# Field-pair attention tower on one core: five chunks of 424 columns a step in place of six of 352, and other fillers at the end

## What was changed

A step is cut into five chunks. In even steps they are 424 columns wide but for the last, of 416; in odd steps the first is of 416 and the others of 424. Ten chunks of a pair of steps fill five ring slots: the middle slot holds the last chunk of the even step and the first of the odd one, and one ReLU empties it into both steps' `fm`. So ReLUs per pair of steps fall from six to five, and PE signals each chunk instead of each slot. Native chunks go from 43 to 38 a tile (15136 to 15984 columns). The last reduction starts its even step before the last ReLUs are done. The first MLP layer takes the products that do not need the pooled sum ahead of the wait for it. At the end, the three fillers (`keep_clock`) after each fields job are left out, and eight stand behind the last one.

```diff
@@ -23,10 +23,11 @@
     STEPS = P // GROUPS
     ALL = T * STEPS
     COLS = GROUPS * PAIRS
-    CHUNK = 352
-    SLOTS = 3
-    CHUNKS = 2 * SLOTS
-    assert CHUNKS * CHUNK == COLS
+    CHUNKS = 5
+    SLOTS = CHUNKS
+    WIDE, THIN = 424, 416
+    EDGES = ([0, 424, 848, 1272, 1696, 2112], [0, 416, 840, 1264, 1688, 2112])
+    assert EDGES[0][-1] == EDGES[1][-1] == COLS and ALL % 2 == 0
     H1, H2 = w1.shape[1], w2.shape[1]
     M1, M2 = H1 // P, H2 // P
 
@@ -38,10 +39,10 @@
     FN = STEPS // FJ
 
 
-    NATIVE_2 = (2, 4, 5, 8, 9, 11, 12, 14, 15, 17, 18)
+    NATIVE_2 = (2, 5, 8, 11, 14, 17)
     NATIVE = [2 if S % STEPS in NATIVE_2 else 1 for S in range(ALL)]
-    NATIVE[0], NATIVE[1] = 5, 4
-    SPLIT = CHUNKS - 1
+    NATIVE[0], NATIVE[1] = 4, 3
+    SPLIT = COLS - THIN
     INNER_BUFS, HI_BUFS, LO_BUFS, FM_BUFS = 3, 3, 2, 3
     RING = 3
 
@@ -64,7 +65,8 @@
 
     units = [("x_t", 0, c) for c in range(XJ)]
     for S in range(ALL):
-        units += [("hidden", S, j) for j in range(SLOTS)] + jobs_of(S)
+        pair, odd = divmod(S, 2)
+        units += [("hidden", pair, j) for j in ((3, 4) if odd else (0, 1, 2))] + jobs_of(S)
     units += [("fields", T - 1, c) for c in range(FJ)] + [("mlp", T - 1, n) for n in range(3)]
     place = {u: n for n, u in enumerate(units)}
 
@@ -83,8 +85,8 @@
         x_rows = sb("x_rows", [P, F, D])
         xt = sb("xt", [D, 2, P, FX])
         inner = sb("inner", [D, INNER_BUFS, COLS])
-        inner_hi = sb("inner_hi", [D, HI_BUFS, SPLIT * CHUNK], FP32R)
-        inner_lo = sb("inner_lo", [D, LO_BUFS, SPLIT * CHUNK], FP32R)
+        inner_hi = sb("inner_hi", [D, HI_BUFS, SPLIT], FP32R)
+        inner_lo = sb("inner_lo", [D, LO_BUFS, SPLIT], FP32R)
         fm = sb("fm", [P, FM_BUFS, COLS])
 
         GB = 34 * (STEPS // 2 - 1) + 34
@@ -180,9 +182,14 @@
         def fields_in(c):
             return min(FU, F - FU * c)
 
-        def natives_slot(S):
-
-            return SLOTS * S + -(-NATIVE[S] // 2)
+        def native_cols(S):
+            return EDGES[S % 2][NATIVE[S]]
+
+        def chunk_place(S, c):
+
+            pair, odd = divmod(S, 2)
+            j, h = divmod(CHUNKS * odd + c, 2)
+            return slot(("hidden", pair, j)), h
 
         block = ctx.enter_context(nc.Block())
 
@@ -263,26 +270,32 @@
             for t in range(T):
                 gather(t)
             pool.wait_ge(s_lo, ALL - 2)
-            pool.wait_ge(s_hidden, SLOTS * (ALL - 2))
+            pool.wait_ge(s_hidden, CHUNKS * (ALL - 2))
             nc.gpsimd.memset(inner[:, TAIL_INNER, 0:2 * QS * FN * I], 0.0).then_inc(s_tail_zero, 1)
 
         @block.scalar
         def _(act):
-            def relu(S, j):
-                act.wait_ge(s_hidden, SLOTS * S + j + 1)
+            def relu(pair, j):
+                act.wait_ge(s_hidden, 2 * (SLOTS * pair + j + 1))
+                S = 2 * pair
                 if j == 0 and S >= FM_BUFS:
                     act.wait_ge(s_red, (S - FM_BUFS) // 2 + 1)
-                dst = fm[:, S % FM_BUFS, 2 * j * CHUNK:2 * (j + 1) * CHUNK].rearrange("p (h n) -> p h n", h=2)
-                nc.scalar.activation(dst, slot(("hidden", S, j))[:, :, 0:CHUNK], ACT.Relu,
+                if j == 2 and S + 1 >= FM_BUFS:
+                    act.wait_ge(s_red, (S + 1 - FM_BUFS) // 2 + 1)
+                n = THIN if j == 2 else WIDE
+                at = [(S + c // CHUNKS) % FM_BUFS * COLS + EDGES[c // CHUNKS][c % CHUNKS] for c in (2 * j, 2 * j + 1)]
+                first = fm[:, 0, 0:1]
+                dst = bass.AP(tensor=first.tensor, offset=first.offset + at[0],
+                              ap=[first.ap[0], [at[1] - at[0], 2], [1, n]])
+                nc.scalar.activation(dst, slot(("hidden", pair, j))[:, :, 0:n], ACT.Relu,
                                      bias=attn_b_sb[:, 0:1]).then_inc(s_fm, 1)
 
             def round_inner(S):
                 act.wait_ge(s_inner, S + 1)
                 if S >= HI_BUFS:
-                    act.wait_ge(s_hidden, SLOTS * (S - HI_BUFS + 1))
-                n = CHUNKS - NATIVE[S]
-                nc.scalar.copy(inner_hi[:, S % HI_BUFS, 0:n * CHUNK], inner[:, S % INNER_BUFS, NATIVE[S] * CHUNK:])\
-                    .then_inc(s_hi, 1)
+                    act.wait_ge(s_hidden, CHUNKS * (S - HI_BUFS + 1))
+                at = native_cols(S)
+                nc.scalar.copy(inner_hi[:, S % HI_BUFS, 0:COLS - at], inner[:, S % INNER_BUFS, at:]).then_inc(s_hi, 1)
 
             def exps(t):
                 act.wait_ge(s_max, t + 1)
@@ -342,15 +355,16 @@
             round_inner(1)
             for S in range(ALL):
                 t, s = divmod(S, STEPS)
-                relu(S, 0)
+                relu(S // 2, 2 if S % 2 else 0)
                 if s == EXP_AT and t > 0:
                     exps(t - 1)
                 if S + 2 < ALL:
                     round_inner(S + 2)
                 if s == SCALE_AT and t > 0:
                     scale_attn(t - 1)
-                relu(S, 1)
-                relu(S, 2)
+                relu(S // 2, 3 if S % 2 else 1)
+                if S % 2:
+                    relu(S // 2, 4)
                 for kind, of, c in jobs_of(S):
                     if kind == "x_t":
                         evacuate_xt(of, c)
@@ -379,7 +393,7 @@
             def product(S):
                 if S >= INNER_BUFS:
                     dve.wait_ge(s_lo, S - INNER_BUFS + 1)
-                    dve.wait_ge(s_hidden, natives_slot(S - INNER_BUFS))
+                    dve.wait_ge(s_hidden, CHUNKS * (S - INNER_BUFS) + NATIVE[S - INNER_BUFS])
                 t, s = divmod(S, STEPS)
                 x = xt[:, t % 2, GROUPS * s:GROUPS * (s + 1), :]
                 a = x[:, :, 0:F]
@@ -393,11 +407,10 @@
             def rest_of_inner(S):
                 dve.wait_ge(s_hi, S + 1)
                 if S >= LO_BUFS:
-                    dve.wait_ge(s_hidden, SLOTS * (S - LO_BUFS + 1))
-                n = CHUNKS - NATIVE[S]
-                nc.vector.tensor_tensor(inner_lo[:, S % LO_BUFS, 0:n * CHUNK],
-                                        inner[:, S % INNER_BUFS, NATIVE[S] * CHUNK:],
-                                        inner_hi[:, S % HI_BUFS, 0:n * CHUNK].bitcast(FP32), ALU.subtract).then_inc(s_lo, 1)
+                    dve.wait_ge(s_hidden, CHUNKS * (S - LO_BUFS + 1))
+                at = native_cols(S)
+                nc.vector.tensor_tensor(inner_lo[:, S % LO_BUFS, 0:COLS - at], inner[:, S % INNER_BUFS, at:],
+                                        inner_hi[:, S % HI_BUFS, 0:COLS - at].bitcast(FP32), ALU.subtract).then_inc(s_lo, 1)
 
             def gnn_block(t):
                 g = gnn_t[:, t * P:(t + 1) * P].rearrange("a (s j) -> a j s", j=GROUPS)
@@ -510,40 +523,40 @@
                     pe.wait_ge(*taken_out(units[n]))
 
             def hidden(S):
-                native = NATIVE[S]
                 pe.wait_ge(s_inner, S + 1)
-                for j in range(SLOTS):
-                    unit = ("hidden", S, j)
-                    claim(unit)
-                    for h in range(2):
-                        c = 2 * j + h
-                        dst = slot(unit)[:, h, 0:CHUNK]
-                        if c < native:
-                            last = nc.tensor.matmul(dst, attn_wt[:], inner[:, S % INNER_BUFS, c * CHUNK:(c + 1) * CHUNK],
-                                                    start=True, stop=True)
-                            continue
-                        if c == native:
-                            pe.wait_ge(s_lo, S + 1)
-                        at = (c - native) * CHUNK
-                        hi, lo = inner_hi[:, S % HI_BUFS, at:at + CHUNK], inner_lo[:, S % LO_BUFS, at:at + CHUNK]
-                        nc.tensor.matmul(dst, attn_wt_lo[:], hi, start=True, stop=False)
-                        nc.tensor.matmul(dst, attn_wt_hi[:], lo, start=False, stop=False)
-                        last = nc.tensor.matmul(dst, attn_wt_hi[:], hi, start=False, stop=True)
-                    last.then_inc(s_hidden, 1)
+                for c in range(CHUNKS):
+                    begin, end = EDGES[S % 2][c:c + 2]
+                    bank, h = chunk_place(S, c)
+                    dst = bank[:, h, 0:end - begin]
+                    if h == 0:
+                        claim(("hidden", S // 2, (CHUNKS * (S % 2) + c) // 2))
+                    if c < NATIVE[S]:
+                        nc.tensor.matmul(dst, attn_wt[:], inner[:, S % INNER_BUFS, begin:end], start=True, stop=True)\
+                            .then_inc(s_hidden, 1)
+                        continue
+                    if c == NATIVE[S]:
+                        pe.wait_ge(s_lo, S + 1)
+                    at = begin - native_cols(S)
+                    hi, lo = inner_hi[:, S % HI_BUFS, at:at + end - begin], inner_lo[:, S % LO_BUFS, at:at + end - begin]
+                    nc.tensor.matmul(dst, attn_wt_lo[:], hi, start=True, stop=False)
+                    nc.tensor.matmul(dst, attn_wt_hi[:], lo, start=False, stop=False)
```

(20 more changed lines are left out.)

## The program it belongs to

```python
e = jnp.stack([tbl_0[ids[:, 0]], ..., tbl_32[ids[:, 32]]], axis=1)      # (1024, 33, 128)
row, col = np.triu_indices(33, k=1)                                      # 528 pairs
inner = x[:, row] * x[:, col]
fm = jax.nn.relu(jnp.einsum('bpd,ad->bpa', inner, attn_W) + attn_b)
scores = jnp.einsum('ba,bpa->bp', gnn_feature, fm)
attn = jax.nn.softmax(scores, axis=1)
attn_output = jnp.einsum('bp,bpd->bd', attn, inner) * 100.0
z = jnp.concatenate([gnn_feature, attn_output], axis=1)
h = jnp.concatenate([z, r_gnn_feature], axis=1)
h = jnp.maximum(h @ W_top1 + b_top1, 0.0)
h = jnp.maximum(h @ W_top2 + b_top2, 0.0)
y = h @ W_top3
```

## Baseline

| | us |
|---|---|
| median of 3 runs | 1306.75 (1306.15 to 1306.79) |
| the profiled execution | 1305.15 |
| its span | 1303.1 |
| PE matmuls busy | 1219.5 (94%), 9486 instructions |
| PE weight loads busy | 951.5 (73%) |
| DVE busy | 1160.7 (89%) |
| ACT busy | 1066.3 (82%), 1166 instructions |
| chain that ended last, by engine | PE 69%, ACT 18%, issue 9%, POOL 2%, DVE 1% |

### Profiler output for the unedited kernel

One profiled execution on the slowest core, in us unless ns is written; L12 is line 12 of the kernel. 1 busy time (PEld: TensorE's weight loads), 2 busy tenths in 40 slices (PEclk: granted clock), 3 DMA queues, 4 the chain that ended last, 5 costly groups with the idle time before them and its releaser, 6 DMA issues.

```text
span 1303.1 us, 22956 instructions
## 1 busy us (share of the span) xinstructions
PE 1219.5 (94%) x9486; PEld 951.5 (73%) x9486; DVE 1160.7 (89%) x643; ACT 1066.3 (82%) x1166; POOL 479.5 (37%) x271
## 2 busy tenths in 40 slices
PE   1499999999999999999999999999999999999997
PEld 1377777777777877778777777777777787777776
DVE  2499899997999989998999989999899988999964
ACT  2488999789887998879987799878988799877872
POOL 6586784018800486006840088102880000000000
DMA  3212310311113111130102111031111300012000
GB/s 105 99 34 85 64 30 25 108 37 29 33 27 109 31 28 27 29 114 25 32 24 86 58 31 31 15 112 38 29 31 29 104 17 1 1 44 59 13 1 1
DMA packets 54294, 58.58 MB, mean 45 GB/s; under 512 B 10536, under 2 KB 48560, under 8 KB 53168
## 3 DMA queue, kind: packets, MB, share of 16 engines
q1 hardware_dynamic: 45728, 39.81, 10.2%
q0 software_dynamic: 8448, 17.32, 5.0%
q10 hardware_dynamic: 16, 0.00, 0.0%
HBM read 36.12 MB, written 17.31 MB: 41 GB/s over the span
## 4 chain that ended last, share of the span: by engine, by line
PE 69%; ACT 18%; issue 9%; POOL 2%; DVE 1%; DMA 0%; ACTq 0%; POOLq 0%
PE scores L551 19%; PE ring L522 13%; PE ring L529 11%; PE ring L531 9%; PE ring L530 9%; ACT inner_hi L284 8%; ACT fm L276 8%; PE ring L579 4%; POOL x_rows L252 2%; PE ring L561 2%; PE ring L596 1%; PE scores L607 1%; ACT exp_pairs L292 1%; ACT attn L300 1%; DVE inner L391 1%
## 5 line engine op out<-in xcount | busy, mean ns | idle before, releaser
L276 ACT ACTIVATE fm<-ring,attn_b_sb 128x704 f32<-128x704 f32 x768 | 621.8, 867 | 165.6 <-PE ring L522 95.5
L391 DVE TENSOR_TENSOR inner<-xt 128x2112 f32<-128x2112 f32 x256 | 602.3, 2353 | 90.0 <-PE ring L531 37.8
L252 POOL DMA_INDIRECT x_rows<-in_tbl,ids_all x264 | 477.0, 1807 | 496.6 <-PE ring L561 407.0
L398 DVE TENSOR_TENSOR inner_lo<-inner,inner_hi 128x1760 fp32r<-128x1760 f32 (+2 forms) x256 | 473.5, 1850 | 18.1 <-ACT inner_hi L284 17.9
L529 PE MATMUL ring<-inner_hi,attn_wt_lo 128*128 128x352 f32 x1185 | 452.4, 382 | 20.3 <-ACT fm L276 17.3
L284 ACT CAST inner_hi<-inner 128x1760 fp32r<-128x1760 f32 (+2 forms) x256 | 401.0, 1567 | 5.4 <-DVE inner L391 5.4
L530 PE MATMUL ring<-inner_lo,attn_wt_hi 128*128 128x352 f32 x1185 | 382.4, 323 | 0.0
L531 PE MATMUL ring<-inner_hi,attn_wt_hi 128*128 128x352 f32 x1185 | 382.2, 323 | 0.0
L529 PEld LDWEIGHTS ring<-inner_hi,attn_wt_lo 128*128 128x128 f32 x1185 | 222.8, 188 | 79.6 <-ACT fm L276 54.8
L522 PE MATMUL ring<-inner,attn_wt 128*128 128x352 f32 x702 | 265.8, 482 | 12.5 <-ACT fm L276 8.0
L551 PE MATMUL scores<-fm,gnn_blocks 128*32 128x264 f32 x4096 | 254.4, 389 | 3.9 <-ACT exp_pairs L292 3.0
(11 more groups left out here) (50 smaller groups left out, 268.5 us busy)
## 6 DMA issues: line engine op xcount, KB each, us to landing
x_dram<-x_rows SPq DMA_DIRECT2D x8, 2112.0 KB, 6.7
x_fields<-x_dram SPq DMA_DIRECT2D x120, 128.0 KB, 3.0
x_rows<-in_tbl,ids_all POOLq DMA_INDIRECT x264, 3.5
attn_t<-attn_turned SPq DMA_DIRECT2D x112, 32.0 KB, 1.9
w_sb<-in_W_top SPq DMA_DIRECT2D x2, 512.0 KB, 6.3
x_rows<-x_dram SPq DMA_DIRECT2D x8, 128.0 KB, 3.9
x_fields<-in_r_gnn_feature SPq DMA_DIRECT2D x1, 512.0 KB, 4.1
h<-in_W_top SPq DMA_DIRECT2D x1, 256.0 KB, 6.2
```

What stands on the lines that cost most here:

```text
L252: nc.gpsimd.indirect_dma_start(out=x_rows[:, f, :], out_offset=None, in_=tables[f], in_offset=bass.IndirectOffsetOnAxis(ap=ids_all[:, t, f ...
L276: nc.scalar.activation(dst, slot(("hidden", S, j))[:, :, 0:CHUNK], ACT.Relu, bias=attn_b_sb[:, 0:1]).then_inc(s_fm, 1)
L391: nc.vector.tensor_tensor(dst, a, b, ALU.mult).then_inc(s_inner, 1)
L398: nc.vector.tensor_tensor(inner_lo[:, S % LO_BUFS, 0:n * CHUNK], inner[:, S % INNER_BUFS, NATIVE[S] * CHUNK:], inner_hi[:, S % HI_BUFS, 0: ...
```

## On the chip

New time over old: 0.9761, so faster.

| | before | after |
|---|---|---|
| median, us | 1306.45 (1304.79 to 1306.79, 4 runs) | 1274.63 (1273.96 to 1275.62, 4 runs) |
| span of the profiled execution | 1303.1 | 1272.7 |
| PE matmuls | x9486, 1219.5 us busy | x8752, 1208.2 us busy |
| ACT busy | 1066.3 | 1045.2 |
| DVE busy | 1160.7 | 1150.1 |

The ratio is 0.9761 (95% interval 0.9749 to 0.9774): 31.8 us faster, where 19 us were forecast and 1278 us was the lower bound.

The account below looks back on a forecast made before the run. The prediction took PE to bound most of the span, ACT where transposes and MLP jobs load it. Savings of 6 (matmuls) + 10 (waits on ACT) + 3 (end) = 19 us gave 1288 us, range 1278 to 1299.

Parts of the forecast that it names:

- the term for PE's waits on ACT: Where PE waits for ACT to empty ring slots: cheaper ReLUs and an earlier ACT start were to gain 10 us.
- Fewer, wider matmuls save 6 us net: PE's split chunks: 645 matmuls fewer at about 13 ns each save 8 us; more native columns give 2 us back.
- 31 us of ACT are saved, and about 10 count: ReLUs, five a pair for six: 31 us less ACT, counting only where PE waits or ACT is slower; 10 us.
- The ReLU holds back the first split product for 17.0 us: At source line L529, PE was held back by the ReLU for 17.0 us, one place where ACT savings would count.
- The shared slot lets ACT begin one chunk earlier: After a reduction, ACT's burst begins one chunk earlier; counted within the 10 us, without its own size.
- The end brings 3 us: Kernel's end: 2 us without fillers between fields jobs, 1 us together from early MLP products and the earlier last reduction.
- The way to a slower end: Middle slot emptied late stalls PE half a microsecond in 128 pairs with a job: 1312 us; chance of slower 0.04.

## Review

### Why the forecast had the right sign and too small a gain

Forecast were 1288 us (1278 to 1299); measured were 1274.63 against 1306.45, outside the range. The main cause of the 31.8 us: before, PE waited 0.4 to 0.5 us for a ring slot that ACT had not emptied yet, in eight of the sixteen even steps of a tile, and now it does not. Where nothing else held it up, such an even step took 3.60 us and takes 3.11 to 3.18; an odd one took 3.10 and takes 3.12. Two runs show it from both sides. With the old chunks untouched and only ACT's rounding in the odd steps shortened by 0.4 us (480 columns left out), the old kernel took 1277.85 us. With the new chunks untouched and only the ReLU of the middle slot, the one that two steps share, held back by one chunk, the new kernel took 1334.57 us.

The step of the forecast that failed is the term for PE's waits on ACT, 10 us, sized from the 17.0 us of idle time in front of the matmuls; chunks and shared slot together made 27 us, although the 6 us counted for fewer matmuls did not come. Point by point:

- **"Fewer, wider matmuls save 6 us net": wrong, they save nothing.** The forecast took 0.16 us for an fp32r matmul of 352 columns, 0.147 of it streaming at 2.4 GHz (the granted clock is 1.00), and held the other 13 ns to be a fixed cost of each. The mean start to start from the second product of a chunk to the third is 160.6 ns before and 192.5 after, over 1185 and 971 chunks: 14 ns above the streaming of 352 columns, 16 ns above that of 423 (the mean width). So it is not fixed between these two sizes. 3555 matmuls at 160.6 ns were 571 us and 2913 at 192.5 are 561. The native chunks, those done as one full fp32 product, give more than that back: the forecast counted 2 us, from 0.48 us each before and 0.6 after (482 ns is the recorded duration of one of the two instructions of such a chunk); the traces have 0.59 and 0.71 (from native start to the second split product less one interval, in even steps with one native chunk), so 351 took 207 us and 309 take 219. The forecast's own prices would not have given 2 us either: 351 at 0.48 and 309 at 0.6 are 17 us more, of which some 8 are columns that the split chunks no longer stream; that leaves about 9. The Trainium skill ("TensorE: Matmul & The Clock Gate", section "Wait — 56ns, not 53.3ns?") states a fixed cost of about 2.5 ns a matmul at the full clock; for these fp32r products the traces show more, and not fixed, and the measurement decides. A step without a wait takes 3.10 us with six chunks and 3.12 with five. With the wide chunks but each step in three slots of its own and six ReLUs a pair, the kernel took 1325.51 us, because the waits grew.
- **"31 us of ACT are saved, and about 10 count": the mechanism was near, its measure wrong.** The relation that was used, a share of the total of ACT's savings, does not hold. One extra copy of 0.2 us a pair, 26 us of ACT in all, put where ACT waits for PE anyway, left the new kernel at 1274.47 us; put between the rounding and the ReLU behind it, where it delays that ReLU by 0.10 us, it cost 2.6 us. What counts is one chain of ACT behind each reduction: ReLU, rounding, ReLU. In the pair of steps that was followed in the traces it ended 4.55 us into the odd step, where PE wanted the slot at 4.18; it now ends at about 4.3 and PE wants the slot at 4.41. A shift of 0.4 us between the two was worth most of the 27 us, because the wait of 0.4 to 0.5 us recurred in eight of the sixteen pairs of a tile, some 64 in all. The 27 us are a net sum: per tile the even steps lost 3.6 us and the jobs 0.7, and the odd steps rose by 1.0.
- **"The ReLU holds back the first split product for 17.0 us": the wrong row for the size.** That is the idle time in front of the matmuls. An fp32r matmul of 352 columns is recorded as 0.32 us long but the next one starts after 0.16, so the first 0.16 us of every wait lie under the modelled end of the matmul ahead, and waits shorter than that do not show at all. In one pair of steps of the old kernel the matmul row says 0.24 us where the gap between starts was 0.56 in place of 0.16. The weight load of the same line says 0.53, and in total 54.3 us in 91 waits, against 22.8 in 76 after. The forecast read the smaller row, and so could not see that more than 17 us were to be had. The Trainium skill ("Perfetto Trace Analysis", section "Identifying the Most-Contended Engine") warns that matmul busy time is no good measure of how near PE is to its limit, because matmuls are pipelined; the trace agrees: 94% busy, with a hole of 0.4 to 0.5 us in eight of the 32 steps of a tile.
- **"The shared slot lets ACT begin one chunk earlier": right, and the largest part of the shift, though it had no price of its own.** ACT begins 1.00 us into the odd step in place of 1.38 (1.58 with wide chunks and two of them to wait for). Taking just this away cost 60 us.
- **"The end brings 3 us": right, somewhat small.** The old kernel with the new end alone was 4.5 us faster, 3.6 us by the spans: 2.6 behind the last exponential, 1.0 by the last reduction.
- **The way to a slower end, PE stalled on the middle slot in every pair with a job, half a microsecond each: it came, but far smaller.** The five odd steps of a tile that follow a transpose job (19 to 27) take 0.17 to 0.18 us more than before (3.28 in place of 3.10 in four of them), 0.9 of the 1.0 us that the odd steps of a tile rose by. It was close: with the middle slot's ReLU held back by one chunk these four took 3.85, and the kernel was 28 us slower than before. Chunks of 424 are a gain only together with the early ReLU.

### What to carry to other kernels

Where two engines hand buffers round a short ring, do not price a faster instruction by its total: take one period, write down when the producer wants the buffer back and when the chain of the consumer gives it, and see whether the change makes the two cross. Waits of a pipelined engine are read from the distance of starts, or from its weight loads, not from the idle time before matmuls. And before calling a remainder per instruction fixed, compare two sizes of the same instruction.

### What the runs showed of the hardware

- The time of an fp32r matmul above its streaming time was not the same at two widths: 160.6 ns start to start at 352 columns, 192.5 at a mean of 423, 14 and 16 ns above columns at 2.4 GHz, 9 to 10% in both.
- A wait of the weight load that ends just in time for the matmul still costs: in one pair of the new kernel the load waited 0.16 us and its matmul started on pace, but the next one started 0.27 us later in place of 0.19.
- An ACT copy of one column lasted 0.18 us between a rounding and a ReLU but put the ReLU off by only 0.10 us.
- In the new kernel's profiled execution the granted clock fell to a mean of 0.60 from 1244 to 1248 us (to 1.2 GHz for a part of it), behind 2.09 us in which PE had waited for the exponential; the run with the copy off the chain had the same wait and a clock of 1.00 there, so what decides it stays open. The 24 fillers took 7.26 us where the kernel before took 5.61. The first weight load of the fields jobs came 8.16 us behind the start of the exponential instead of 7.97.
